# Attention over 16 tiles: the order of VectorE's small operations, and the fillers on TensorE

### Which function is being tuned?

```python
x = x + expert_mixture(layernorm(x))                    # the stage before, combined per tile
q = (layernorm(x) @ Wq.T + bq)                          # 16 heads x 8
scores = einsum('nhsd,nhtd->nhst', q, k) / sqrt(8)
scores = where(attn_mask == 0, -inf, scores)
out = einsum('nhst,nhtd->nhsd', softmax(scores), v)
x = x + out @ Wo.T + bo
```

### Which lines change?

`aggregate` is split in two: the aggregate of the statistics, and `spread`, which adds EPS to the variance for GpSimd. In the loop over tiles they no longer stand behind the statistics at the end of an iteration, but in the next one: the aggregate between the reciprocal and the scale, the spread behind the scale. On TensorE the fillers of the ramp go from 2, 2 and 8 a tile to 1, 1 and none, and 5, 4 and 5 are put before the last tile's transposes, its values and its output.

```diff
     def aggregate(self, dve, t):
         dve.wait_ge(self.measured, t + 1)
         dve.bn_aggr(self.k.aggr[:, t, :], self.k.stats[:, t, :]).then_inc(self.aggregated, 1)
+
+    def spread(self, dve, t):
         dve.wait_ge(self.aggregated, t + 1)
         dve.tensor_scalar(self.k.mom[:, 6, t:t + 1], self.k.aggr[:, t, 1:2], EPS, None,
                           ALU.add).then_inc(self.spread_ready, 1)
...
         self.aggregate(dve, t)
+        self.spread(dve, t)
...
-            following, ahead = t + 1 < NT, t + self.AHEAD < NT
+            following, ahead, behind = t + 1 < NT, t + self.AHEAD < NT, 1 <= t and t + self.AHEAD - 1 < NT
             if t >= 1:
                 self.invert(dve, t - 1)
+            if behind:
+                self.aggregate(dve, t + self.AHEAD - 1)
+            if t >= 1:
                 self.scale(dve, t - 1)
+            if behind:
+                self.spread(dve, t + self.AHEAD - 1)
             if t >= 1 and following:
                 self.reduce(dve, t + 1)
...
                 self.take_stats(dve, t + self.AHEAD)
-                self.aggregate(dve, t + self.AHEAD)
...
         for t in range(2):
             self.turn_x(pe, t)
-            keep_busy(pe, k, 2, 2)
+            keep_busy(pe, k, 4, 1)
             self.make_q(pe, t)
-            keep_busy(pe, k, 2, 2)
+            keep_busy(pe, k, 4, 1)
             self.scores(pe, t, products)
-            keep_busy(pe, k, 4, 8)
         self.turn_x(pe, 2)
         for t in range(NT):
+            if t + 1 == NT:
+                keep_busy(pe, k, 0, 5)
             self.turn(pe, t)
...
                 self.scores(pe, t + 2, products)
+            elif t + 1 == NT:
+                keep_busy(pe, k, 0, 4)
             self.values(pe, t)
...
+        keep_busy(pe, k, 0, 5)
         self.output(pe, NT - 1)
```

### Where does the old version spend its time?

One profiled execution on the slowest core, in us unless ns is written; L12 is line 12 of the kernel. 1 busy time (PEld: TensorE's weight loads), 2 busy tenths in 40 slices (PEclk: granted clock), 3 DMA queues, 4 the chain that ended last, 5 costly groups with the idle time before them and its releaser, 6 DMA issues. The chain is left out here.

```text
span 514.8 us, 9052 instructions; the slowest of 8 cores (508.1 to 514.8 us)
## 1 busy us (share of the span) xinstructions
PE 431.5 (84%) x3246; PEld 356.5 (69%) x3246; DVE 369.1 (72%) x833; ACT 237.3 (46%) x403; POOL 201.8 (39%) x213
## 2 busy tenths in 40 slices
PE   5969992799899999989999779776887798799776
PEld 4768971488789989655555568665575586688765
DVE  5887949258966663689999676974569993757495
ACT  1446042255456661455555514853468452333342
POOL 3540001465534404666563035991002952100492
PEclk9789866589999999999999858898999989999898
DMA  7996030111312441110104960001944600000920
GB/s 176 287 254 199 1 82 3 31 46 52 52 52 60 62 42 37 32 33 22 32 22 151 294 225 2 3 0 40 311 148 163 169 1 2 0 1 12 222 101 10
DMA packets 23563, 44.14 MB, mean 86 GB/s; under 512 B 3824, under 2 KB 14000, under 8 KB 21600
## 3 DMA queue, kind: packets, MB, share of 16 engines
q1 hardware_dynamic: 21248, 38.91, 25.8%
q0 software_dynamic: 2272, 4.66, 5.3%
HBM read 39.69 MB, written 3.87 MB: 85 GB/s over the span
## 5 line engine op out<-in xcount | busy, mean ns | idle before, releaser
L472 PE MATMUL PS<-identf 128*128 128x128 f32 x466 | 62.8, 295 | 6.3 <-PEq L298 3.3
L472 PEld LDWEIGHTS PS<-identf 128*128 128x128 f32 x466 | 60.7, 211 | 9.8 <-issue 9.2
L943 POOL DMA_INDIRECT RB<-l0f_xn_rows,RB x39 | 37.1, 952 | 51.1 <-PE PS L951 41.1
L2225 POOL TENSOR_TENSOR RW<-RW,RD 128x512 f32<-128x512 f32 x15 | 22.4, 1517 | 71.9 <-DMA RD<-l2f_kept 35.4
L1048 DVE TENSOR_TENSOR l0f_hid_rest<-PS,l0f_hid_high 128x512 fp32r<-128x512 f32 x39 | 26.9, 691 | 25.6 <-ACT l0f_hid_high L1028 25.4
L981 PE MATMUL PS<-l0f_parts,l0f_hid_high 128*128 x156 | 41.6, 300 | 0.4 <-DVE l0f_hid_rest L1048 0.4
L1241 POOL DMA_INDIRECT RB<-l0f_y_rows,RB x32 | 31.5, 984 | 24.9 <-DMA l0f_y_rows<-RB 18.0
L982 PE MATMUL PS<-l0f_parts,l0f_hid_rest 128*128 x156 | 38.3, 279 | 0.0
L1022 ACT ACTIVATE RB<-PS 128x512 f32<-128x512 f32 x39 | 23.4, 599 | 23.1 <-PE PS L962 14.2
L1887 POOL TENSOR_TENSOR RB<-RW 128x1024 f32<-128x1024 f32 x16 | 30.9, 1963 | 6.0 <-ACT RW L1859 6.0
L981 PEld LDWEIGHTS PS<-l0f_parts,l0f_hid_high 128*128 128x128 f32 x156 | 29.5, 189 | 0.8 <-issue 0.8
(11 more groups left out here) (459 smaller groups left out, 1226.7 us busy)
## 6 DMA issues: line engine op xcount, KB each, us to landing
l0f_y_rows<-RB SPq DMA_DIRECT2D x39, 64.0 KB
l0f_whole<-in_w SPq DMA_DIRECT2D x4, 512.0 KB, 11.5
l0f_whole<-in_w_row SPq DMA_DIRECT2D x4, 512.0 KB, 12.0
l0f_whole<-in_w SPq DMA_DIRECT2D x1, 2048.0 KB, 19.8
RA<-in_wg SPq DMA_DIRECT2D x2, 1024.0 KB, 15.3
RA<-in_wu SPq DMA_DIRECT2D x2, 1024.0 KB, 17.6
RA<-in_wd SPq DMA_DIRECT2D x2, 1024.0 KB, 20.2
RC<-in_wg SPq DMA_DIRECT2D x2, 1024.0 KB, 9.2
```

The source lines that it names most:

```text
L472: pe.matmul(k.PS[:, bank, 0:P], k.identf[:], k.identf[:], start=True, stop=True)
L943: pool.indirect_dma_start(out=self.XG[n % self.RING], out_offset=None, in_=self.xn_rows, in_offset=bass.IndirectOffsetOnAxis(ap=z.index_u[ ...
L2225: eng.tensor_tensor(hid, hid, spread, ALU.mult).then_inc(done, 1)
```

### How long did it take before?

| | before |
|---|---|
| device time, median of 3 runs | 519.04 us (519.0 to 520.11) |
| the profiled execution's own time | 516.49 us |
| its span, slowest core (all: 508.1 to 514.8) | 514.8 us |
| VectorE busy, 221 to 282 us (steady tiles) | 58.62 of 61.00 us |
| TensorE granted clock, 202 to 221 us (ramp) | 1.00 |
| the same, 221 to 282 us | 1.00 |
| the same, 282 to 300 us (tail) | 0.77 |
| the same, 300 to 312 us (start of the next stage) | 0.50 |

### Did it help?

New time over old: 1.0118, so slower.

The kernel became slower: 524.86 us in the median (523.34 to 527.53), against 519.02 us for the kernel before beside it; the ratio is 1.0118, with a 95% interval of 1.0092 to 1.0143. The profiled execution took 526.06 us, its span is 524.3 us.

What follows compares the result with a forecast made beforehand. VectorE was taken to bound the steady tile. Savings of 3.9 us in 12 tiles, 1.0 in the ramp and 1.3 in the tail summed to 6.2 us, giving 512.8 us, range 508 to 517.

Steps and rivals of the forecast that it cites:

- VectorE limits the steady tile: Steady tile: VectorE has no idle row; filling gaps between dependent small operations saves net 0.32 us a tile, 3.9 us for 12.
- comes 1.3 us later: Steady tile: GpSimd gets the spread 1.3 us later, yet the normalised tile is ready barely when ScalarE reaches it today.
- The ramp: Start of the stage: eight fillers hold the second tile's transpose for 1.95 us; VectorE then holds part, so 1.0 us counted.
- the tail: End of the stage: with the clock kept up, the last transposes, values and output save some 1.3 us.
- what may come back: Start of the next stage, also at the low clock: part may be regained, counted only as the range's downward reach.
- The way to a slower end that the forecast named: Ramp without fillers: clock falls, first work doubles (about 4.4 us at full level), TensorE sets tile, 522 us; slower chance 0.06.

### Why was the prediction wrong?

The forecast was a gain of 6.2 us, and the kernel lost 5.8. The cause of the loss: on cores 0 to 3 the signal that TensorE has finished a tile's values comes 1.3 to 1.5 us late when GpSimd starts the second of its two row gathers just before it, and the new order of VectorE's operations put the gathers there. The ten steady tiles from the second to the twelfth reciprocal went from 51.0 us to between 56.8 and 58.4 us on these four cores, and the slowest core sets the time. Without the gathers from the fifth tile on, with the rows of the first four tiles added again, they took 47.4 us.

- **VectorE limits the steady tile, and putting other work between its dependent operations saves 0.32 us of it: the mechanism was right, on half of the chip.** Cores 4 to 7 went from 51.0 to 47.5 us for ten tiles, 0.35 us a tile. The forecast read this from one core and took it for all, 3.9 us for 12 tiles (12 times 0.32 is 3.8); cores 0 to 3 lost 6.6 us in ten tiles instead.
- **The step that failed: the spread (the variance plus EPS, which VectorE hands to GpSimd) comes 1.3 us later, and that was followed only to the normalised tile.** There it held: ScalarE had no idle time before it on core 7 of the kernel after and 0.22 us on core 1. But GpSimd works in order: behind the root and the bias addition it issues the two gathers, so these moved later too. On core 3 of the kernel before, the second gather started 1.44 us before the values ended, and their signal was 0.28 us late at most in the steady tiles; on core 1 of the kernel after it starts 0.19 us before their end, and the signal is 1.45 us late.
- **It then closes into a loop.** A late signal delays the reciprocal, this the spread, this the next gathers. On core 1 second gather to reciprocal took 1.67 us, reciprocal to spread 1.19, spread to second gather 3.05, together 5.91 us; the spacing of the second gathers is 5.91 us. TensorE's work no longer enters the sum, and of VectorE's only the stretch from reciprocal to spread. With the gathers put 0.4 us sooner behind the spread, by moving GpSimd's bias addition behind them, the ten tiles of these cores fell to between 53.8 and 54.8 us and the ratio to the kernel before to 1.0033.
- **The forecast took the end of TensorE's row for the moment of its signal.** The profile before had a hint: the first tile's reciprocal on core 3 waited 1.93 us for values that had ended 1.14 us earlier by their row. In the steady tiles the slack was 0.41 us between the signal and a free VectorE, and the change used it up.
- **Fillers.** They were no loss: alone they gave 515.56 us against 517.42 for the kernel before beside them, ratio 0.9968 (0.9938 to 0.9998). The ramp was taken for 1.0 us and gave 0.7 in the mean of the cores in the full change; the tail and the start of the next stage were taken for 1.3 us and what may come back, and gave 2.4. The last tile's transposes took 1.04 us on every core of the kernel after; before, they took 1.86 on core 3, from which the forecast read its tail, but 1.09 or 1.10 on five of the eight cores.
- **The way to a slower end that the forecast named was another.** It was a low clock in the ramp, with fewer fillers, and a TensorE that then sets the tile, 522 us. The granted clock did fall in the ramp (0.85 to 0.92 on cores 1 and 3 from 200 to 221 us, against 1.00), yet the ramp got no longer there; on core 4 alone (0.84) it took 15.8 us in place of 14.3. From 221 to 282 us the clock was 1.00 on every core. VectorE's new order with the old fillers was slow too: 526.34 us, ratio 1.0174.

In the stage, cores 0 to 3 lose 6.6 us over the ten tiles and 1.0 in the two around them, and win 1.1 in the ramp, 1.1 in the last tiles and 1.6 behind them, net 3.8 us. The rest of the measured 5.8 us is not assigned; the untouched parts before and behind the stage took 2.2 us more on these cores in the profiled execution, and they differ by some us between cores and executions.

Open: what in the chip holds the signal, why it is the values' signal and not that of the scores (37 of these fell due in the same stretch of the kernel before, on time), why cores 4 to 7 never show it, and whether a single gather would do it. The transfers do not span the delay: in one tile of core 1 the signal fell due at 258.52 and came at 259.97, and the packets ran from 258.77 to 259.34 and again from 260.13. That leaves the work of issuing on GpSimd as the likelier holder, which is argued and not shown.

### What carries over to other kernels?

Follow a moved operation not only to its reader but to everything that the reader's engine does after it in order: here the transfers behind the root mattered, not the root. Look at the steady tile on every core, since two dies can answer oppositely and the slowest core counts. Where an engine waits for TensorE, compare the release with the end of TensorE's row: a gap that is hidden today is slack that the next change can use up.

### What did the runs show of the hardware?

- TensorE's signal for the value products, and for the transposes right behind them, can be held while GpSimd issues indirect gathers: up to 1.52 us, on cores 0 to 3 only. In the kernels before and after, all signals of the stage that were held came 1.44 to 1.84 us after the start of the second gather of a pair (up to 2.27 us with the fillers changed alone). Signals of the scores were not held: 37 of them fell due 0.39 to 1.00 us after a second gather's start on these cores of the kernel before and came within 0.02 us. What a first gather alone would do to the values' signal is not shown, since no values ended between the starts of the two. VectorE's and ScalarE's signals were never held in the stage: the statistics that began at 258.64 on core 1 ended at 258.94, and their signal came at 258.95.
- Two VectorE operations that do not depend on each other overlap by some 0.07 to 0.09 us (reciprocal of 0.94 us, the aggregate 0.86 after its start).
